# Router logits in two products: stationary weights in four column strips, then a gathering product

**Profiler page.** How to read it: one execution, slowest core, us unless ns; L and a number is a source line. 1 busy time by engine, 2 the same in 40 slices (tenths; PEclk the granted TensorE clock), 3 DMA queues, 4 the chain that set the end, 5 groups by cost and what they waited for, 6 DMA issues and landing times. The chain is left out here.

```text
span 3573.7 us, 61644 instructions
## 1 busy us (share of the span) xinstructions
PE 3211.0 (90%) x20366; PEld 1661.6 (46%) x20366; DVE 2111.2 (59%) x5862; ACT 1218.6 (34%) x2823; POOL 1669.2 (47%) x924
## 2 busy tenths in 40 slices
PE   4567999999999999999999999999999998787997
PEld 2333434444444444444444444444444444355775
DVE  6853344466646664666466646664666467655655
ACT  3661333333333332333233323333333233311111
POOL 5740345355435553555355535553555356543332
PEclk8878999999999999999999999999999998878999
DMA  5872300112121101010101010101010100206996
GB/s 178 307 267 63 108 31 1 45 48 79 52 75 34 37 14 57 16 37 13 55 19 37 13 55 19 37 13 55 19 37 13 54 19 13 77 1 184 258 256 146
DMA packets 123825, 253.64 MB, mean 71 GB/s; under 512 B 38844, under 2 KB 41532, under 8 KB 121072
## 3 DMA queue, kind: packets, MB, share of 16 engines
q1 hardware_dynamic: 79168, 200.36, 16.8%
q0 software_dynamic: 44048, 49.26, 5.4%
q10 hardware_dynamic: 288, 0.00, 0.0%
HBM read 144.61 MB, written 202.16 MB: 97 GB/s over the span
## 5 line engine op out<-in xcount | busy, mean ns | idle before, releaser
L979 POOL TENSOR_TENSOR a_first_probs<-a_first_probs,a_probs 128x2048 f32<-128x2048 f32 (+2 forms) x256 | 950.3, 3712 | 936.8 <-ACT a_probs L1064 845.1
L1234 DVE CUSTOM_DVE_ANT_0 a_unused<-a_ps_ring,a_work 128x512 bf16<-128x512 f32 (+3 forms) x1536 | 779.1, 555 | 818.1 <-PE a_ps_ring L1574 814.0
L1064 ACT ACTIVATE a_probs<-a_ps_ring 128x512 f32<-128x512 f32 (+3 forms) x1280 | 508.4, 473 | 373.5 <-PE a_ps_ring L1608 266.8
L1598 PE MATMUL a_ps_ring<-a_k_t,a_q_t 32*128 32x512 f32 (+3 forms) x3072 | 434.1, 535 | 87.3 <-DVE a_row_max L1234 64.3
L1574 PE MATMUL a_ps_ring<-a_q_t,a_k_t 32*128 32x512 f32 (+3 forms) x3072 | 389.1, 545 | 14.5 <-DVE a_row_max L1234 12.5
L990 POOL DMA_INDIRECT d_slots<-a_rows,a_place_i x349 | 347.1, 994 | 78.8 <-issue 70.7
L986 POOL TENSOR_TENSOR a_attn_t<-a_attn_t,a_sum_inv 128x512 f32<-128x512 f32 x64 | 81.9, 1280 | 483.6 <-DVE a_sum_inv L1249 483.5
L1598 PEld LDWEIGHTS a_ps_ring<-a_k_t,a_q_t 32*128 32x128 f32 x3072 | 153.8, 184 | 288.2 <-issue 128.3
L1574 PEld LDWEIGHTS a_ps_ring<-a_q_t,a_k_t 32*128 32x128 f32 x3072 | 144.0, 188 | 281.8 <-issue 255.4
L1621 PE MATMUL a_ps_heads<-a_probs,a_values 128*32 128x512 f32 (+3 forms) x2560 | 265.6, 488 | 0.0
L1562 PE MATMUL a_ps_dense<-a_work,a_q_w 128*128 128x512 f32 x512 | 242.0, 616 | 16.4 <-PEq L142 7.5
(11 more groups left out here) (284 smaller groups left out, 4364.4 us busy)
## 6 DMA issues: line engine op xcount, KB each, us to landing
d_hidden<-e_hidden SPq DMA_DIRECT2D x7, 2048.0 KB, 8.2
d_normed_t<-e_normed_t SPq DMA_DIRECT2D x7, 2048.0 KB, 12.2
a_work<-d_normed_t SPq DMA_DIRECT2D x7, 2048.0 KB
a_hidden<-d_hidden SPq DMA_DIRECT2D x56, 256.0 KB, 2.8
out<-a_hidden SPq DMA_DIRECT2D x56, 256.0 KB
d_slots<-a_rows SPq DMA_DIRECT2D x32, 408.8 KB, 5.9
x_rows<-d_slots SPq DMA_DIRECT2D x32, 408.8 KB
x_w_gate<-w_gate SPq DMA_DIRECT2D x16, 512.0 KB
```

What stands on the lines that cost most here:

```text
L979: nc.gpsimd.tensor_tensor(total_of, total_of, probs_of(m)[:, :, 0:width], ALU.add).then_inc(added, 1)
L1064: nc.scalar.activation(probs_of(m)[:, h, 0:width], score_bank(m, h)[:, 0:width], ACT.Exp).then_inc(exp_done, 1)
L1234: nc.vector.tensor_tensor_reduce(unused[:, (HG * k + h) % N_UNUSED, 0:width], row_bank(k, h)[:, 0:width], decay[:, at:at + width], 1.0, NE ...
L1598: nc.tensor.matmul(score_bank(m, h)[:, 0:width], q_t[st.g][dims, j * P:(j + 1) * P], k_t[st.g][dims, i0:i0 + width], start=True, stop=False)
```

**Starting point.**

- median time, 3 runs: 3522.24 us
- profiled execution's span: 3573.7 us
- TensorE busy over the span: 3211.0 us (90%)
- VectorE, ScalarE, GpSimd busy: 59%, 34%, 47%
- TensorE busy from 1500 to 1900 us: 376.51 us of 400, granted clock 0.97
- TensorE busy from 3150 to 3200 us: 40.79 us of 50, granted clock 0.77
- the router's products in the loop (L1657): 448 records, busy 55.2 us
- TensorE idle before score products until VectorE's row maxima, 700 to 3100 us: 50.9 us in 45 waits

**Task.**

```python
logits = h @ gate_w.T                      # 8192 x 512 by 512 x 32
scores = jnp.sqrt(jax.nn.softplus(logits))
_, topk_idx = jax.lax.top_k(scores + bias[None, :], K)   # K = 6 of E = 32
topk_w = jnp.take_along_axis(scores, topk_idx, axis=1)
topk_w = topk_w / jnp.sum(topk_w, axis=-1, keepdims=True) * SCALE
eid = topk_idx.reshape(-1)
...
# each chosen expert: silu(h Wg) * (h Wu), then Wd; weighted and added; plus a shared expert
```

**Change tried.**

`route` becomes two uses of the bank. `mix` takes the router's weights, 32 columns for each of the four chunks of 128 dimensions, as the stationary operand of four column strips; each strip streams its own chunk of the turned rows, so the bank holds four partial logits, 128 partitions (chunk and expert) by 256 tokens. ScalarE copies them to SBUF. The new `route` takes each 128 tokens of that copy as the stationary operand and streams four stacked identities (`gather_chunks`), which adds the four partial sums and gives tokens by experts. `mix` takes the place of `route` in the table, and `route` goes one gap further, to (6, A). Two tiles are dropped or shared to make room for the new constant.

```diff
-QUARTER = (("turn", 0), ("turn", 1), ("route", 0), ("up", 0), ("up", 1), ("place", 0), ("down", 0), ("down", 1))
-QUARTER_AT = {True: ((4, A), (4, C), (5, C), (6, C), (8, C), (11, A), (11, B), (11, C)),
-              False: ((4, A), (4, C), (5, C), (6, C), (8, C), (11, B), (11, B), (11, C))}
+QUARTER = (("turn", 0), ("turn", 1), ("mix", 0), ("route", 0), ("up", 0), ("up", 1), ("place", 0), ("down", 0), ("down", 1))
+QUARTER_AT = {True: ((4, A), (4, C), (5, C), (6, A), (6, C), (8, C), (11, A), (11, B), (11, C)),
+              False: ((4, A), (4, C), (5, C), (6, A), (6, C), (8, C), (11, B), (11, B), (11, C))}
...
-        ("turn", 2, None), ("out", 6, None), ("route", 0, None), ("out", 7, None), ("up", 0, 0),
+        ("turn", 2, None), ("mix", 0, None), ("out", 6, None), ("route", 0, None), ("out", 7, None), ("up", 0, 0),
...
-        ("turn", 6, None), ("route", 1, None), ("up", 0, 2), ("up", 0, 1), ("up", 1, 1),
+        ("turn", 6, None), ("mix", 1, None), ("up", 0, 2), ("route", 1, None), ("up", 0, 1), ("up", 1, 1),
...
+            def take_mixed(into, use):
+                act.wait_ge(use.full, use.n + 1)
+                nc.scalar.activation(into, use.bank[:, 0:into.shape[1]], ACT.Identity).then_inc(use.free, 1)
...
-            def route(tiles, use):
+            def mix(turned, use):
 
                 wait_from_1(pe, use.free, use.n)
-                for n, (rows_t, j) in enumerate(tiles):
+                for n, rows_t in enumerate(turned):
                     for c in range(DC):
-                        mm = nc.tensor.matmul(use.bank[:, n * E:(n + 1) * E], rows_t[:, c, j * P:(j + 1) * P],
-                                              router_w[:, c, :], start=(c == 0), stop=(c == DC - 1))
+                        mm = nc.tensor.matmul(use.bank[c * E:(c + 1) * E, n * 2 * P:(n + 1) * 2 * P], router_w[:, c, :],
+                                              rows_t[:, c, :], start=True, stop=True)
+                mm.then_inc(use.full, 1)
+
+            def route(mixed, n_tiles, use):
+
+                wait_from_1(pe, use.free, use.n)
+                for n in range(n_tiles):
+                    mm = nc.tensor.matmul(use.bank[:, n * E:(n + 1) * E], mixed[:, n * P:(n + 1) * P],
+                                          gather_chunks[:], start=True, stop=True)
                 mm.then_inc(use.full, 1)
...
+        "c_gather_chunks": np.tile(np.eye(E, dtype=np.float32), (DC, 1)),
```

More of the change, by code:

```diff
@@ L661, in attend @@
         router_w = sb("router_w", [P, DC, E])
+        gather_chunks = sb("gather_chunks", [P, E])
         q_b, k_b = sb("q_b", [P, G]), sb("k_b", [P, G])
@@ L695, in attend @@
         soft_e, ranked, chosen = size, soft, soft_ln
-        top, top_f = sb("top", [P, 2, 8]), sb("top_f", [P, 2, 8])
+        top = sb("top", [P, 2, 8])
         is_top = sb("is_top", [P, 2, TOPK, E], BF16)
@@ L700, in attend @@
         place_i = [sb(f"place_i{p}", [P, 2, TOPK], I32) for p in range(2)]
-        late_place_i = [sb(f"late_place_i{q}", [P, 2, TOPK], I32) for q in range(QUARTERS)]
+        late_place_i = [place_i[0]] + [sb(f"late_place_i{q}", [P, 2, TOPK], I32) for q in range(1, QUARTERS)]
         late_top_at = sb("late_top_at", [P, NT, 8], U32)
@@ L715, in attend @@
         late_gate_up = [[probs[q // 2][:, 2 * (q % 2) + m, :] for m in range(MC)] for q in range(QUARTERS)]
+        mixed = gate_up[MC - 1][:, 0:2 * P]
+        late_mixed = [late_gate_up[2 * half + 1][MC - 1] for half in range(2)]
         late_inner = [first_probs[0][:, q, :].rearrange("p (m t) -> p m t", m=MC) for q in range(QUARTERS)]
@@ L737, in attend @@
             top_at: object
-            top_f: object
             place: object
@@ L747, in attend @@
         here = Part(2, stats[:], moments[:], variance[:], rstd[:], square[:], size[:], plus[:], soft_w[:], soft_ln[:],
-                    soft[:], score[:], top[:], top_at, top_f[:], place[:], over[:], total[:], total_inv[:], is_top[:],
+                    soft[:], score[:], top[:], top_at, place[:], over[:], total[:], total_inv[:], is_top[:],
                     at_top, chosen_b[:])
@@ L763, in late_part @@
             tiles = [part_of(*size) for size in sizes]
-            rest = [part_of(*size) for size in ((1, 8), (1, TOPK), (1, TOPK), (1, 1), (1, 1))]
+            rest = [part_of(*size) for size in ((1, TOPK), (1, TOPK), (1, 1), (1, 1))]
             chosen_at = HALF_TILES * (TOPK + half) * E
@@ L798, in attend @@
         consts = [(ident, "c_ident"), (decay, "c_decay")]
-        tail_consts = [(o_w, "o_w"), (sg, "sg"), (su, "su"), (sd, "sd"), (router_w, "router_w"), (router_b, "router_b"),
+        tail_consts = [(o_w, "o_w"), (sg, "sg"), (su, "su"), (sd, "sd"), (router_w, "router_w"), (router_b, "router_b"), (gather_chunks, "c_gather_chunks"),
                        (experts_row, "c_experts"), (token, "c_token")]
@@ L1142, in take_dense @@
                         take_turned(rows_t, arg, use)
+                    elif kind == "mix":
+                        take_mixed(mixed, use)
                     elif kind == "route":
@@ L1183, in _ @@
             take_turned(late_rows_t[0], 1, late("turn", 1))
+            take_mixed(late_mixed[0], late("mix", 0))
             soft_parts(late_parts[0], late("route", 0))
@@ L1192, in _ @@
             take_turned(late_rows_t[3], 0, late("turn", 6))
+            take_mixed(late_mixed[1], late("mix", 1))
             soften_gate(LATE_X + 0, 1, late_inner[0], late_gate_up[0][1], late("up", 1, 0))
@@ L1693, in of_quarter @@
                     turn(x, rows[p], arg, use)
+                elif kind == "mix":
+                    mix([rows_t], use)
                 elif kind == "route":
-                    route([(rows_t, 0), (rows_t, 1)], use)
+                    route(mixed, 2, use)
                 elif kind == "up":
@@ L1753, in _ @@
                     turn(LATE_X + arg // 2, late_rows[arg // 2], arg % 2, use)
-                elif kind == "route":
-                    tiles = range(arg * HALF_TILES, (arg + 1) * HALF_TILES)
-                    for i in tiles:
+                elif kind == "mix":
+                    for i in range(arg * HALF_TILES, (arg + 1) * HALF_TILES):
                         turned = late("turn", i)
                         pe.wait_ge(turned.free, turned.n + 1)
-                    route([(late_rows_t[i // 2], i % 2) for i in tiles], use)
+                    mix([late_rows_t[2 * arg + k] for k in range(2)], use)
+                elif kind == "route":
+                    taken = late("mix", arg)
+                    pe.wait_ge(taken.free, taken.n + 1)
+                    route(late_mixed[arg], HALF_TILES, use)
                 elif kind == "up":
```

**Effect.** The kernel needs nearly the same time, 0.21% more.

The changed kernel takes 3533.22 us (median of 20 runs, 3515.89 to 3541.19) against 3526.03 us for the kernel before (20 runs): a ratio of 1.0021, 95% interval 1.0011 to 1.0031. In a second set of runs it was 3526.59 us against 3526.12 us, ratio 1.0002 (0.9987 to 1.0017). So it is between the same and 0.3% slower, where 20 us less were forecast. Single runs of one kernel lie up to 25 us apart. The two profiled executions scatter more than that, 3573.7 us before and 3514.1 us after, and their difference is not the effect.

A forecast was written before the change was run, and what follows sets the result against it. The prediction took TensorE's queue to bound the eight-batch loop. From 3522.24 us it took 20 us for the router products, with 2 us added and 2 us subtracted for VectorE waits and the last batch: 3502 us, range 3493 to 3513 us.

The forecast's parts named there:

- 20 us less were forecast: Eight-batch loop: router products about 1.2 us in place of 1.9 per quarter, 0.7 us saved 28 times, 20 us.
- the first one: Eight-batch loop: TensorE sets the time, busy about 379 of every 400 us, so queue savings mostly show at the end.
- A tenth of the gain: Loop: VectorE waits may swallow a tenth of the 20 us gain.
- The prices: Each quarter: four-strip products 0.6 us start to start, then two products 0.59 us; together about 1.2 us against 1.9.
- The copy was free: Each quarter: added bank round and ACT copy of 256 columns, about 0.4 us, behind longer score products; counted as nothing.
- the strongest counter-case: Every quarter: ACT late, TensorE waits 0.7 us or more, near 3530 us; chances 0.09 within 0.2%, 0.05 slower.
- A net of some 2 us: Last batch: shorter second-half logits products give some 2 us, though the up product between the new steps returns part.

**Why the prediction was wrong.**

The forecast was 3502 us, in a range of 3493 to 3513, from 3522 us; measured were 3533.22 us against 3526.03 us, 0.1 to 0.3% slower, and the same in a second set of runs.

**The main cause.** The old router products did not cost the loop their 1.9 us per quarter (a quarter is a piece of 256 tokens of the previous batch's tail, and there are 28 in the loop). They stood between the row scores and the next score products, whose third and fourth heads need PSUM banks that VectorE must first free by two row maxima, 0.61 us from one to the next. The second of these ends about 1.6 us after the router's first product starts, in both kernels. The old products covered that time. The new first product lasts 0.57 us, and the score products behind it then take 2.31 us in place of 1.29 us. In the trace the weight load of the third head waits 0.74 us for VectorE's row maximum in 27 of 28 quarters of the changed kernel and in none of the kernel before. So of the 1.33 us taken out ahead of the wait only 0.31 us arrives, and the second product, put behind the score products, adds its own 0.56 us: the attention product comes 0.25 us later than before. With the two row maxima taken over 128 of 512 columns, which leaves 0.3 us of the wait, the changed kernel took 3505.36 us and the kernel before 3520.61 us: with the wait mostly away, 15 us of the forecast 20 us appear.

**The step that failed** is the first one: that TensorE is busy for about 379 of 400 us (376.51 in the table ahead, which changes nothing), "so a microsecond taken from its queue mostly shows at the end". The wait was there to be found: between two ring products the queue needs the banks back, and VectorE takes 0.61 us from one row maximum to the next. A busy share says nothing of what the queue would wait for if it came there sooner. With the old router cut to one of its four chunks of 128 dimensions, which takes 1.34 us from the queue in each quarter, the attention product came 0.31 us earlier, and the kernel took 3510.74 us, 15 us less in place of the 28 x 1.34 = 38 us that the busy share promises. A tenth of the gain had been set aside for waits for VectorE; the wait took 1.02 us per quarter, more than the 0.7 us that were to be gained.

**The prices were right.** Forecast were two new products in 1.2 us in place of 1.9 us; measured were 0.57 + 0.56 = 1.13 us against 1.90 us, and 35.6 us busy in the loop in place of 55.2 us. The four column strips do run together: eight records of 0.39 us take 0.57 us from start to start. The Trainium skill, TensorEngine Tiling (Array Packing), section PSUM Bottleneck, says that packing the array speeds up the products and not the emptying of PSUM, which can then limit. This trace agrees in part: the packed product's own bank was emptied by a copy of 0.38 us that stayed hidden, but the emptying of the ring's banks by VectorE, unchanged at 0.61 us per head, became the limit.

**The copy was free, but the second product was not put in a free place.** ScalarE's copy of 256 columns takes 0.38 us and hides behind the score products, as forecast, and the wait for it, 0.7 us or more per quarter in the strongest counter-case, did not come. The second product went behind the score products, one gap further, where nothing hides its 0.56 us. So the attention product comes 3.44 us after the first router product in place of 3.19 us. In 21 quarters a small wait of the following row scores for ScalarE's exponentials takes up all but 0.04 us of it. In 7 quarters an output projection stands between, and 0.25 us stay. That is 2.6 us slower over the loop. With the second product moved into the gap of the first, TensorE idles 0.50 us per quarter for the copy, and the kernel took 3511.42 us, about 15 us less than the changed kernel beside it (3526.59 us): the attention product comes 0.44 us earlier in each quarter and the gate product 0.23 us or, behind an output projection, 0.45 us; and the mean granted clock is higher, 0.954 against 0.951. The positions give about 8 us of the 15 us; the rest goes with the clock.

**The last batch.** A net of some 2 us was forecast, as the second half's logits would fall from 7 us and GpSimd waited 7.56 us behind them. The logits fell, and the wait was gone in the trace after. But it was gone in a second trace of the kernel before too, which has 169.1 us from the loop's last router product to the first product of the experts, as against 169.1 and 168.2 us after. The first trace had that stretch at 181.8 us, so the 7.56 us of waiting came from one odd execution. With short row maxima it is 173.5 us in the kernel before and 167.8 us in the changed one, so a gain of a few microseconds in the last batch is neither shown nor excluded.

**What stays open.** The traces account for 2.6 us of the 7 us between the medians of the 20 runs each. In the second set of runs the difference was 0.5 us, so most of it may be the granted clock: over its two sets of runs the changed kernel had a mean of 0.949 and 0.951, and for the kernel before it is known only beside the second, 0.950. A real cost of the change in clock was not shown. Why the version with both products in one gap keeps a higher clock is open too, and no run gave the ring more banks.

The Trainium skill, Perfetto Trace Analysis, section Optimization Strategy (under Identifying Performance Opportunities), reads a gap that repeats on the engine that should be saturated as a possible shortage of SBUF or PSUM for the next tile. By that rule, the trace agrees: the gap comes again from quarter to quarter and ends when a bank of the ring is freed. In the rows of the products it does not look like a gap, as the last section shows; in the rows of the weight loads it does, 0.74 us ahead of the third head.

**What to carry to other kernels.**

Before a product is made shorter, ask what the next instruction in the queue waits for, and when that comes: work in front of a wait is free up to the end of the wait. Here that was 1.6 us, to be had from the timeline: the first row maximum starts 0.24 us after the router, the second ends 1.55 us after it, and the third head follows 0.06 us later. When such work is split in two with a copy between, put both halves and the copy into the covered gap, even though the engine then idles in it; here the second product and 0.50 us of idle time there moved the attention product by some 0.1 us (3.00 us after the router, against 2.88 us with a single short product), and the second product one gap further moved it by its full 0.56 us. Look for such a wait in the rows of the weight loads. And trace the kernel before twice: one execution of 3573.7 us, where the timed runs lie at 3526 us, showed waits that a second one did not have.

**What the runs showed that was not expected.**

In the rows of the products, a wait inside a group of packed products is counted as busy. The score products' group kept 3072 records of 0.54 us each, while its busy time rose from 434.1 to 462.7 us (437.8 to 462.6 us in the second traces); in the quarters, records that had run four abreast now ran two abreast. The idle time in front of them fell from 87.3 to 81.6 us in one pair of traces and rose from 83.2 to 88.8 us in the other. The sum of records over busy time (3072 x 0.535 / 434.1 = 3.8 abreast before, 3072 x 0.536 / 462.7 = 3.6 after) shows it, and a row split from x8 into x6 and x2 shows where. The weight loads of the same products name the releaser: waits for row maxima in front of them rose from 113.9 to 128.6 us, and from 111.7 to 133.2 us in the second traces.

The time of one and the same kernel varies with the granted clock by more than the change did. Two windows of the kernel after show a full clock, then a lower mean in the one where TensorE is less busy (columns: window, PE, PEld, DVE, ACT and POOL busy with counts, clock, DMA share, GB/s):

```profile
1410.00:1420.00 10.00, 10.00 (x88) 6.02 (x87) 5.85 (x13) 1.81 (x5) 6.16 (x4) 1.00 0.08 28
1420.00:1430.00 10.00, 7.81 (x42) 3.04 (x40) 7.93 (x32) 0.79 (x4) 3.78 (x3) 0.83 0.08 27
```

A mean of 0.83 is a mix of the two levels, 2.4 and 1.2 GHz. Twenty-five runs of the kernel before had means from 0.946 to 0.953 and times from 3537.0 down to 3516.2 us, and the version with both products in one gap kept 0.952 to 0.956 in all of its ten runs.
